# Writing out GpSimd's gather loops as static indirect loads, without the staging copy of the index columns

## The edit

The loop of 11 turns over 5 written-out iterations becomes 55 iterations written out by Python, so that every wait has a constant and every load a fixed address. The staging buffer, its copy, the wait for it, and the semaphores `staged` and `passed` are gone; the offsets are read from the columns of `src_e` themselves. The same edit of names is made in the three functions that call `gather_rows`.

```diff
-def gather_rows(nc, k, pool, idx, rows, width, table, staged, passed, taken, gathered, kept=()):
-
-
-    with pool.Fori(0, ITERS // REPEAT) as n:
-        for r in range(REPEAT):
-            i = n * REPEAT + r
-            nc.gpsimd.tensor_copy(idx[:, r, :], k.src_e[:, ds(2 * U * i, 2 * U)]).then_inc(staged.sem, 1)
-            pool.wait_ge(*staged.done(i + 1))
-            pool.sem_inc(passed.sem)
-            for u in range(U):
-
-                for c in taken:
-                    pool.wait_ge(*c.free(U * i + u + 1, U))
-                if kept:
-                    pool.wait_ge(*kept[u].free(i + 1, 1))
-                pool.sem_inc(passed.sem)
-                for j in range(2):
-                    nc.gpsimd.indirect_dma_start(rows[:, u, j, 0:width], None, table,
-                                                 bass.IndirectOffsetOnAxis(ap=idx[:, r, 2 * u + j:2 * u + j + 1], axis=0)
-                                                 ).then_inc(gathered[u].sem, 16)
+def gather_rows(nc, k, pool, rows, width, table, taken, gathered, kept=()):
+
+
+    for i in range(ITERS):
+        for u in range(U):
+
+            for c in taken:
+                pool.wait_ge(*c.free(U * i + u + 1, U))
+            if kept:
+                pool.wait_ge(*kept[u].free(i + 1, 1))
+            for j in range(2):
+                t = 2 * (U * i + u) + j
+                nc.gpsimd.indirect_dma_start(rows[:, u, j, 0:width], None, table,
+                                             bass.IndirectOffsetOnAxis(ap=k.src_e[:, t:t + 1], axis=0)
+                                             ).then_inc(gathered[u].sem, 16)
```

In each stage, as here in `edge_max_phase`:

```diff
-        idx = sb("staged_src", [P, REPEAT, 2 * U], I32)
...
-                gather_rows(nc, k, pool, idx, rows, D, k.g_dram, staged, passed, (turned,), gathered)
+                gather_rows(nc, k, pool, rows, D, k.g_dram, (turned,), gathered)
...
-        k.close(ITERS, staged, passed)
```

More of the change, by code:

```diff
@@ L613, in edge_max_phase @@
         pO = [pb(f"picked{p}") for p in range(2)]
-        staged, turned, scanned, back, moved, selected, summed, added, passed = (k.count(n, a) for n, a in (
-            ("src_staged", 0), ("rows_turned", U), ("max_scanned", U), ("max_turned_back", U),
-            ("max_moved", U), ("selection_made", 0), ("window_summed", U), ("window_added", U), ("pool_passed", 0)))
+        turned, scanned, back, moved, selected, summed, added = (k.count(n, a) for n, a in (
+            ("rows_turned", U), ("max_scanned", U), ("max_turned_back", U),
+            ("max_moved", U), ("selection_made", 0), ("window_summed", U), ("window_added", U)))
         gathered = [k.count(f"rows_gathered{u}", 0, 32) for u in range(U)]
@@ L1125, in edge_logits_phase @@
         pU = [ctx.enter_context(nc.psum_tensor(k.own(f"dst_rows{n}"), [P, banks, 512], F32)) for n in range(4)]
-        staged, picked, read, made, dotted, passed, act_passed = (k.count(n, a) for n, a in (
-            ("src_staged", 0), ("dst_rows_picked", 0), ("edge_rows_read", U), ("products_made", 0),
-            ("logits_made", U), ("pool_passed", 0), ("act_passed", 0)))
+        picked, read, made, dotted, act_passed = (k.count(n, a) for n, a in (
+            ("dst_rows_picked", 0), ("edge_rows_read", U), ("products_made", 0),
+            ("logits_made", U), ("act_passed", 0)))
         gathered = [k.count(f"rows_gathered{u}", 0, 32) for u in range(U)]
@@ L1147, in _ @@
             def _(pool):
-                gather_rows(nc, k, pool, idx, rows, width, table, staged, passed, (read,), gathered, kept)
+                gather_rows(nc, k, pool, rows, width, table, (read,), gathered, kept)
             @block.tensor
@@ L1569, in edge_sum_phase @@
         pO = [ctx.enter_context(nc.psum_tensor(k.own(f"window_sum{p}"), [P, banks, 512], F32)) for p in range(U)]
-        staged, selected, weighed, summed, added, passed, act_passed = (k.count(n, a) for n, a in (
-            ("src_staged", 0), ("selection_made", U), ("rows_weighed", U), ("window_summed", U), ("window_added", U),
-            ("pool_passed", 0), ("act_passed", 0)))
+        selected, weighed, summed, added, act_passed = (k.count(n, a) for n, a in (
+            ("selection_made", U), ("rows_weighed", U), ("window_summed", U), ("window_added", U),
+            ("act_passed", 0)))
         if table is not None:
@@ L1585, in _ @@
                 def _(pool):
-                    gather_rows(nc, k, pool, idx, rows, width, table, staged, passed, readers, arrived)
+                    gather_rows(nc, k, pool, rows, width, table, readers, arrived)
             if on_pool:
@@ L1709, in edge_sum_phase @@
             k.close(STEPS, pool_weighed)
-        if table is not None:
-            k.close(ITERS, staged, passed)
         k.close(ITERS, *arrived)
```

## The program it belongs to

```python
# layer 0, edge convolution: maximum over the edges of a node
diff = h[src] - h[dst]
seg_max = jax.ops.segment_max(diff, dst, num_segments=n)
...
# layer 1, two transformer convolutions with 4 heads
alpha = jnp.einsum('ehc,ehc->eh', q[dst], k[src]) / jnp.sqrt(jnp.float32(out_ch))
...
out = jax.ops.segment_sum(alpha[..., None] * v[src], dst, num_segments=n)
...
# layer 2, GATv2
m = x_l[src] + x_r[dst]
logits = jax.nn.leaky_relu(m, NEG_SLOPE_GAT) @ att
```

## Where the time went without the edit

| | |
|---|---|
| median of three runs | 5364.48 us |
| time of the profiled execution, its span | 5384.4 us |
| GpSimd (POOL) busy | 2637.9 us (49%) |
| VectorE (DVE) busy | 3137.3 us (58%) |
| TensorE (PE) busy | 3184.5 us (59%) |
| ScalarE (ACT) busy | 2063.3 us (38%) |
| indirect loads of the five stages (L763) | 2200, mean 950 to 984 ns |
| staging copies (L752) | 275, 57.6 us |
| instruction queue | 86 packets, 0.70 MB |

### One profiled run, no edit

The page is one execution under the profiler, slowest core; times in us unless marked ns, Lnnn a source line. Parts: engine busy times, 40 slices in busy tenths (PEclk is TensorE's granted clock), DMA queues, the critical chain, the costliest instruction groups (busy, mean ns, idle before and its releaser), DMA issues. The chain is left out here.

```text
span 5384.4 us, 95373 instructions
## 1 busy us (share of the span) xinstructions
PE 3184.5 (59%) x14992; PEld 2194.0 (41%) x15026; DVE 3137.3 (58%) x7176; ACT 2063.3 (38%) x9453; POOL 2637.9 (49%) x3039
## 2 busy tenths in 40 slices
PE   4666644466664997899655546777523333474344
PEld 3555533344443886444222224555421212363223
DVE  5555544666666775232566665555675555556786
ACT  0111112266664775100566655666502222363000
POOL 2777768076764665000577747676516776200000
PEclk9555566699997999899999988999855555576555
DMA  2232333044442333111677755666514444342230
GB/s 55 71 73 72 72 112 117 26 123 121 122 120 70 78 78 122 69 47 39 181 214 214 215 150 162 185 189 189 142 40 120 123 121 121 94 108 63 95 121 13
DMA packets 363555, 598.14 MB, mean 111 GB/s; under 512 B 64247, under 2 KB 250745, under 8 KB 362685
## 3 DMA queue, kind: packets, MB, share of 16 engines
q0 software_dynamic: 117296, 334.91, 23.2%
q1 hardware_dynamic: 198636, 218.98, 13.6%
q10 hardware_dynamic: 47520, 43.27, 2.8%
HBM read 496.30 MB, written 100.61 MB: 111 GB/s over the span
## 5 line engine op out<-in xcount | busy, mean ns | idle before, releaser
L1226 ACT ACTIVATE products<-products 128x128 f32<-128x128 f32 (+1 forms) x3080 | 911.9, 297 | 952.3 <-DVE products L1203 474.4
L1685 PE MATMUL window_sum<-weighted_rows,selection 128*128 128x258 f32 (+1 forms) x4400 | 1041.3, 392 | 280.8 <-ACT weighted_rows L1622 153.3
L1685 PEld LDWEIGHTS window_sum<-weighted_rows,selection 128*128 128x128 f32 x4400 | 835.5, 208 | 486.6 <-ACT weighted_rows L1622 237.9
L763 POOL DMA_INDIRECT src_rows<-h_dram,staged_src x880 | 838.3, 953 | 359.7 <-issue 242.7
L1622 ACT ACTIVATE weighted_rows<-src_rows,logits_conv 128x129 f32<-128x129 f32 x2200 | 692.0, 391 | 356.1 <-DMA src_rows<-v_dram,staged_src 233.1
L1182 DVE TENSOR_TENSOR products<-dst_rows,src_rows 128x258 f32<-128x258 f32 (+1 forms) x1320 | 596.7, 507 | 347.2 <-DMA src_rows<-k_dram,staged_src 151.4
L1226 ACT ACTIVATION_READ_ACCUMULATOR products<-products x3080 | 574.2, 186 | 0.0
L763 POOL DMA_INDIRECT src_rows<-v_dram,staged_src x440 | 433.1, 984 | 187.2 <-issue 85.3
L1162 PE MATMUL dst_rows<-u_table,one_hot 128*128 x2640 | 375.0, 293 | 241.2 <-DVE products L1182 230.4
L1162 PE MATMUL dst_rows<-q_table,one_hot 128*128 x1287 | 351.6, 412 | 257.1 <-DVE products L1182 207.1
L763 POOL DMA_INDIRECT g_rows<-g_dram,staged_src x440 | 418.0, 950 | 174.9 <-issue 119.0
(11 more groups left out here) (415 smaller groups left out, 4774.9 us busy)
## 6 DMA issues: line engine op xcount, KB each, us to landing
slots_dram<-src_rows SPq DMA_DIRECT2D x440, 132.0 KB
src_rows<-slots_dram SPq DMA_DIRECT2D x440, 132.0 KB, 2.1
one_hot<-hot_dram ACTq DMA_DIRECT2D x330, 128.0 KB
mask_all<-mask_dram SPq DMA_DIRECT2D x110, 128.0 KB, 3.0
local_dst<-dloc_dram SPq DMA_DIRECT2D x55, 256.0 KB, 3.5
hot_dram<-one_hot POOLq DMA_DIRECT2D x55, 256.0 KB, 3.6
src_rows<-h_dram,staged_src POOLq DMA_INDIRECT x880
src_lo<-lo_dram SPq DMA_DIRECT2D x55, 256.0 KB, 3.3
```

The lines of the kernel that those rows point to most:

```text
L763: nc.gpsimd.indirect_dma_start(rows[:, u, j, 0:width], None, table, bass.IndirectOffsetOnAxis(ap=idx[:, r, 2 * u + j:2 * u + j + 1], axis= ...
L1226: last = nc.scalar.activation(part, part, ACT.Copy, accum_out=k.logits[:, h, ds(2 * U * i + 2 * u + j, 1)])
L1685: last = nc.tensor.matmul(pO[u][:, b, 0:bw], sel[:, u, j, :], msg[:, u, j, b * bw:(b + 1) * bw], start=(j == 0), stop=(j == 1))
```

## Expected

GpSimd's own load sequence was taken to bound the five gather stages; 0.88 us a turn, 48 us a stage, gives 242 us, lowered to 235 for the k and v stages: 5364 - 235 = 5129 us, range 5095 to 5205.

## Timing with the edit

Run time went down by 4.8%.

The changed kernel takes 5111.79 us (median of four runs, 5106.93 to 5114.58), beside 5368.26 us for the kernel before: a ratio of 0.9522 (95% interval 0.9508 to 0.9537), 256.5 us less.

The account below looks back on a forecast made before the run.

Parts of the forecast that it names:

- GpSimd's sequence sets the pace: Five gather stages: GpSimd's own sequence of loads, and no consumer, bounds them; VectorE's 247 us wait exceeds what the change removes.
- the loads stay 0.30 us apart: GpSimd's loads in the gather stages: the 0.30 us gap between one load and the next would not shrink.
- The term 0.88 us a turn, 242 us: Between GpSimd's turns: 1.18 us becomes 0.30, saving 0.88 us a turn, 48 us a stage, 242 us over five stages.
- The 602 us given for the h stages: Two h stages: each was said to span 602 us, like the 440 loads of the g and k stages.
- The deduction of 7 us for the v stage and for crowded transfers in the k and v stages: v stage's extra 30 us stay, k and v transfers get more crowded: saving cut from 242 to 235 us.
- The feared fetching of straight-line code: GpSimd, gather stages: instruction fetch halts of 2.15 us in each of 275 turns lose 509 us, near 5630 us; slower: 0.05.

## Review

### Why the prediction was right

The forecast was 5129 us (5095 to 5205), by 235 us saved; 256.5 us were saved, and the time lies in the range.

*Main cause.* GpSimd issued the 440 loads of each of five stages back to back, and once in each of 55 turns it lost about 0.9 us around the copy of the index columns; the change takes that out. Most of it was owed to the semaphore steps that stood behind the wait for the copy: with the copy and its wait put back in the written-out kernel 63 us came back (5174.5 us), with the semaphore steps added to them another 172 us (5346.9 us), and the last 26 us to the kernel before (5372.5 us beside that run) belong to the loop with its computed waits and addresses. By the gap between two loads: 0.30 us in the changed kernel, 0.48 with the copy, 1.10 with copy and steps, 1.18 before.

The traces show what the steps do.
*That GpSimd's sequence sets the pace: right.* All five stages shortened as its turn did: the g stage from first to last load by 53.4 us, the k stage by 53.0, the v stage by 45.4, the h stages by 57.8 and 51.1. VectorE's products went on waiting for rows, 217 us instead of 247.

*That the loads stay 0.30 us apart: right.* They are, in every run here, with the loop or without it.

*The term 0.88 us a turn, 242 us: right in kind, a little small.* The gap in the h and v stages, where each slot has one more computed wait, was 0.08 us longer than in the g stage that it was read from (idle 1.06 us instead of 0.98), 54 x 0.08 x 3 = 13 us over three stages. And GpSimd had stood for 2.13 to 2.15 us twice in each stage, in the g stage at its 114th and its 330th load; the sum left these out, and without them 2 x 1.85 = 3.7 us a stage went, 18 us in all. By the traces the gaps at the turns gave 253 us, the halts 18 and somewhat shorter loads 3, and longer waits in the v stage took back 14: the 260 us by which the five stages shortened. The 602 us given for the h stages were the lengths of cut stretches; the stages took 607 and 611 us.

*What the 0.88 us are made of: not told apart.* The prediction priced the copy, its semaphore round trip and the loop's register work as one lump, read from the trace, which was enough for the sum; it didn't name the semaphore steps, which made the greater part. Taken singly, the copy and its round trip are 0.18 us of it, and the loop put back without the copy cost nothing (5098.8 us). The copy and the steps are dear only together and in that order, with the loop or without it: with loop, steps and copy all kept, but the copy issued one turn ahead, the kernel took 5144.5 us. Neither the writing out nor the removal of the copy was needed for 0.89 of the gain ((5372.5 - 5144.5) / 256.5).

*The deduction of 7 us for the v stage and for crowded transfers in the k and v stages: right for v, not needed for k.* The v stage gained 45.4 us, 8 less than the g stage. The timeline of the changed kernel there, at a turn of VectorE's own loop:

```profile
3192.11 0.95 POOL L756 DMA_INDIRECT src_rows<-v_dram,src_e  x1 [0.30 <-issue]
...
3195.82 0.43 DVE L1630 TENSOR_TENSOR selection<-iota_row,dloc_e 128x256 f32<-128x256 f32 x1 [7.14 <-issue]
3196.16 0.48 DVE L1637 TENSOR_SCALAR weighted_rows<-src_rows,logits_conv 128x129 f32<-128x129 f32 x2
...
3197.42 0.95 POOL L756 DMA_INDIRECT src_rows<-v_dram,src_e  x1 [4.36 <-DVE weighted_rows L1637]
```

VectorE stands for 7.14 us without waiting for anything that the profile shows (nine times in this stage, for 5.8 to 7.1 us), and GpSimd, four slots ahead at most, then waits 4.36 us for a free buffer. Nine such waits (1.89 to 4.36 us) add up to 24.9 us in this stage, one in about 52 us. In the kernel before VectorE stood as often, for 4.8 to 6.5 us, and GpSimd stood before eight of the same nine loads, but for 10.3 us in all (0.39 to 2.75 us each); its slower beat hid more of it. The k stage had no such cost: its DMA share rose from 0.72 to 0.78, 235 GB/s instead of 215, and it gained as much as the g stage. Only in the GAT stage did loads get longer: 73 of the 440 took more than 1.0 us where 22 had, 5.3 us in sum, which the forecast didn't have.

*The feared fetching of straight-line code: it did not hold GpSimd up.* The instruction queue moved 0.14 MB more, and no gap between two loads of the g, h and k stages of the changed kernel is longer than 0.4 us.

### What to carry to other kernels

On an engine that issues transfers back to back, look at the gap between two of them and ask what stands in it that isn't in the other gaps; a wait for something issued just before, followed by a bare semaphore step, cost 172 us here, where the copy itself cost 63. Issue the producer one turn ahead (5144.5 us with loop and steps kept), or leave no semaphore step between the wait and the load (5174.5 us), before writing a loop out. An experiment that puts back one part of a change alone can clear every part of it; then put them back together.

### What was not expected of the hardware

Copy and round trip on GpSimd itself are cheap where no step stands between: with the copy put back alone, the load that waits for the 128x8 copy starts 0.27 us after its end, sooner than the 0.30 us after another load.

The place of GpSimd's halt goes by the number of loads, and whether it shows goes by the order of the program: 2.04 to 2.15 us before the 114th and the 330th load of every stage in the kernel before (a loop) and in the written-out kernel with copy and steps, 0.58 us before the 114th load of the g stage with the copy alone, and 0.30 us, the common gap, in the changed kernel and in the two with the copy one turn ahead. What it does there was not found.

TensorE's granted clock in the g stage rose with the pace of the loads, from a mean of 0.57 of full speed before to 0.70 after (0.63 with the copy alone put back, 0.71 with the loop and no copy): a mix of its levels of 1.2 and 2.4 GHz with more of the upper one after. TensorE waits for gathered rows in this stage in either kernel (187.6 us on its matmul rows and 106.5 on its weight-load rows after, 200.2 and 80.5 before), and GpSimd's own gaps and loads account for all of the stage's 53.4 us: 47.3 at the turns, 3.7 from the two halts, 2.4 from shorter loads. So no part of the g stage's gain is left for the clock.
